# Depooling rewritten around a resident first feed-forward weight, with integer rounding in the mixing stage

**Trace summary.** The page is one execution under the profiler, slowest core; times in us unless marked ns, Lnnn a source line. Parts: engine busy times, 40 slices in busy tenths (PEclk is TensorE's granted clock), DMA queues, the critical chain, the costliest instruction groups (busy, mean ns, idle before and its releaser), DMA issues. The chain is left out here.

```text
span 2853.5 us, 46381 instructions
## 1 busy us (share of the span) xinstructions
PE 2588.1 (91%) x16298; PEld 2386.3 (84%) x16298; DVE 1720.0 (60%) x2707; ACT 1327.2 (47%) x2294; POOL 516.8 (18%) x767
## 2 busy tenths in 40 slices
PE   5849999698999999999999999999999777999279
PEld 3548888587999999999999999999999766989157
DVE  7656665434666666666675666666666555257842
ACT  3221111223555555555554555555555435358732
POOL 3211011000111111111211211111111255001600
PEclk8969999899999999999999999999999888999689
DMA  5261222235222223222223222222222062112411
GB/s 134 78 187 58 80 90 74 91 117 178 76 77 82 71 73 108 78 74 78 81 72 103 77 77 74 82 79 72 72 76 77 6 189 71 29 61 87 162 37 52
DMA packets 174621, 245.34 MB, mean 86 GB/s; under 512 B 10795, under 2 KB 139819, under 8 KB 174484
## 3 DMA queue, kind: packets, MB, share of 16 engines
q1 hardware_dynamic: 173332, 236.21, 28.1%
q10 hardware_dynamic: 1152, 7.34, 0.6%
HBM read 197.37 MB, written 46.14 MB: 85 GB/s over the span
## 5 line engine op out<-in xcount | busy, mean ns | idle before, releaser
L120 PE MATMUL psum<-p_wh,p_ch 128*125 128x256 f32 x1536 | 442.7, 288 | 0.9 <-DVE p_kt L1274 0.9
L121 PE MATMUL psum<-p_wl,p_ch 128*125 128x256 f32 x1536 | 431.7, 281 | 0.0
L122 PE MATMUL psum<-p_wh,p_cl 128*125 128x256 f32 x1536 | 431.7, 281 | 0.0
L120 PE MATMUL psum<-p_ch,p_wh 128*128 128x374 f32 (+1 forms) x1024 | 344.3, 336 | 11.4 <-DVE p_cl L1265 11.4
L1221 ACT ACTIVATE p_p<-psum,p_negm 112x751 f32<-112x751 f32 x256 | 225.0, 884 | 256.5 <-DVE p_negm L1293 256.5
L122 PE MATMUL psum<-p_ch,p_wl 128*128 128x374 f32 (+1 forms) x1024 | 343.9, 336 | 0.0
L121 PE MATMUL psum<-p_cl,p_wh 128*128 128x374 f32 (+1 forms) x1024 | 342.6, 335 | 0.0
L1274 DVE TENSOR_TENSOR p_kt<-psum,p_kt 64x376 fp32r<-64x376 f32 (+1 forms) x256 | 140.1, 547 | 262.1 <-ACT p_kt L1204 260.2
L1164 POOL TENSOR_TENSOR p_hold<-p_rinv 112x1 f32<-112x1 f32 x256 | 49.8, 195 | 1343.0 <-DVE p_rinv L1300 1343.0
L120 PEld LDWEIGHTS psum<-p_wh,p_ch 128*125 128x125 f32 x1536 | 285.4, 186 | 1.1 <-DVE p_kt L1274 1.1
L121 PEld LDWEIGHTS psum<-p_wl,p_ch 128*125 128x125 f32 x1536 | 285.9, 186 | 0.0
(11 more groups left out here) (262 smaller groups left out, 5921.4 us busy)
## 6 DMA issues: line engine op xcount, KB each, us to landing
kv_land<-in_ctx_t SPq DMA_DIRECT2D x256, 376.0 KB, 3.4
p_q<-scratch_qT SPq DMA_DIRECT2D x64, 224.0 KB, 3.7
p_wq<-in_w_q SPq DMA_DIRECT2D x24, 384.0 KB, 3.6
scratch_wdq<-p_wt SPq DMA_DIRECT2D x24, 384.0 KB, 2.6
p_xt<-scratch_x SPq DMA_DIRECT2D x10, 896.0 KB, 5.9
kv_wland<-in_wkv SPq DMA_DIRECT2D x8, 1024.0 KB, 10.8
p_ctxn<-in_ctx SPq DMA_DIRECT2D x8, 896.0 KB, 8.2
scratch_x<-p_xt SPq DMA_DIRECT2D x8, 896.0 KB, 4.8
```

Of the source, the lines that this page charges most:

```text
L120: nc.tensor.matmul(out, a_hi, b_hi, start=first, stop=False)
L121: nc.tensor.matmul(out, a_hi, b_lo, start=False, stop=False)
L122: return nc.tensor.matmul(out, a_lo, b_hi, start=False, stop=last)
```

**Old kernel.**

| what | before |
|---|---|
| median of 3 runs | 2851.17 us (2848.41 to 2854.47) |
| the profiled execution: its time, its span | 2855.63 us, 2853.5 us |
| TensorE, VectorE, ScalarE, GpSimd busy | 91%, 60%, 47%, 18% of the span |
| depooling: distance matrix of chunks 1, 2, 3 starts; last closing ends | 55.96, 83.92, 111.85; 143.01 us |
| depooling: one normalising pass of four tiles on VectorE (chunk 2), one comparison pass | 5.74 us, 3.29 us |
| feed-forward: first transfer issued, last part of W2 split | 148.93 us, 187.96 us |
| mixing stage: first rounding, last maximum ends | 2660.53 us, 2725.62 us |

**Reference program.**

```python
# x: (8, 224, 512), ctx: (8, 750, 1024); four blocks, each x = x + tanh(gate) * block(layernorm(x))
# 1 depooling: h = rmsnorm(y) * g_res;  out = h @ W_in.T + b_in + depool[plug]
#   depool: a decaying running sum over rmsnorm(ctx)[:, :, :512] * g_init
#   plug:   cumsum(boundary marks set at cumsum(patch_lens) - 1) - 1, clipped at 0
# 2 feed-forward: relu(y @ W1 + b1) @ W2 + b2          W1: 512 x 2048, W2: 2048 x 512
# 3 cross-attention to ctx, 16 heads (not touched here)
# 4 quantised feed-forward, inner width 1536; its end is the mixing stage:
gate = act_qdq(gate * sig)                # act_qdq: round(x / scale) clipped to 16 bits, times scale
o = act_qdq(gate * up)
out = o @ lpbq_dequant(w_down).T
```

**Patch.** The depooling gets W1 as a resident weight: its four quarters are loaded and split during the depooling, and the feed-forward stage loads and splits only W2 and finds its first chunk of rows already reloaded. The two bias products of each tile become one more row of the decay product. Normalising moves from VectorE to ScalarE, the comparison with the indices becomes narrow per-sequence compares in bf16, identity and index rows are built on VectorE, the transfers of the prologue are reordered, and rows are stored per tile. Some double buffers become single. In the mixing stage ScalarE writes rounded 32-bit integers, VectorE multiplies them as integers, and GpSimd does nothing there; VectorE takes over its splitting of the down weight.

```diff
--- before.py
+++ after.py
...
-def phase_depool(nc, psum, ident, tg, d):
+def phase_depool(nc, psum, ident, tg, w1, xring, x1_out, x1_in, d):
...
+        (wland,), (mh1, ml1, _) = m.shared([("wland", [P, KD, D], F32)],
+                                           [("mh1", [P, 2, CH], F32R), ("ml1", [P, 2, CH], F32R), ("pad", [P, 256], F32)])
+        mh, ml = (m.sb("mh0", [P, 2, CH], F32R), mh1), (m.sb("ml0", [P, 2, CH], F32R), ml1)
...
-        yh, yl = m.sb("yh", [P, 2, KD, CH], F32R), m.sb("yl", [P, 2, KD, CH], F32R)
+        yh, yl = m.sb("yh", [P, KD, CH], F32R), m.sb("yl", [P, KD, CH], F32R)
...
-                sp.dma_start(wland[:, :, :], d["w_in_t"].rearrange("(k p) n -> p k n", p=P)).then_inc(w_in, 16)
-                sp.dma_start(gres[:, :], d["g_res_cols"]).then_inc(w_in, 16)
+                load_ctx(0, 0)
...
+                sp.dma_start(gres[:, :], d["g_res_cols"]).then_inc(w_in, 16)
+                sp.dma_start(wland[:, :, :], d["w_in_t"].rearrange("(k p) n -> p k n", p=P)).then_inc(w_in, 16)
+                load_ctx(0, 1)
                 load_x(1)
                 load_x(2)
+                next_ctx(1)
+                load_w1(0)
                 for c in range(NC):
...
+                    for n in range(NT):
+                        sp.wait_ge(x_new, NT * c + n + 1)
+                        sp.dma_start(rows("x1", c, n), xs[c % RX][:, n, :]).then_inc(x_out, 16)
+                        if c + RX < NC:
...
+                        if n == 0 and c + 2 < NC:
+                            next_ctx(c + 2)
+                        if n == 1 and c + 1 < NC:
+                            load_w1(c + 1)
+                    if c == 2:
+                        sp.wait_ge(x_out, 16 * NT * (c + 1))
+                        sp.dma_start(xring[:, 0], d["x1"][0:CH, :].rearrange("(n p) d -> p n d", p=TT)).then_inc(x1_in, 16)
...
+                        act.wait_ge(tr_ready, NT * (c - 1) + n + 1)
+                    a(y[:, n, :], xs[c % RX][:, n, :], ACT.Identity, bias=nb[:, c % 2, n:n + 1],
+                      scale=rs[:, c % 2, n:n + 1]).then_inc(y_ready, 1)
...
+                    normalise(0, n)
+                act.wait_ge(w_in, 32)
+                for k in range(KD):
+                    a(wh[:, k, :], wland[:, k, :], ACT.Copy, scale=gres[:, k:k + 1]).then_inc(w_hi, 1)
...
+                act.wait_ge(b_hi, 1)
+                for i in (0, 2):
+                    act.dma_start(f(uh[TT:TT + 1, i, :]), f(bh[:, :])).then_inc(bias_in, 16)
+                act.wait_ge(b_lo, 1)
+                for i in (0, 2):
+                    act.dma_start(f(ul[TT:TT + 1, i, :]), f(bl[:, :])).then_inc(bias_in, 16)
...
+                for c in range(NC - 1):
+                    normalise(c + 1, 0)
+                    normalise(c + 1, 1)
+                    square(c + 1, 0)
+                    square(c + 1, 1)
+                    square(c + 1, 2)
+                    y_high(c + 1, 0)
+                    square(c + 1, 3)
+
+                    w1_high(c)
+                    y_high(c + 1, 1)
+                    normalise(c + 1, 2)
+                    u_high(c + 1, 0)
+                    u_high(c + 1, 1)
...
-                    yield
-                    dve.wait_ge(rstd_ready, c + 1)
-                    for n in range(NT):
-                        if c:
-                            dve.wait_ge(tr_ready, NT * (c - 1) + n + 1)
-                        v.tensor_scalar(y[:, n, :], x[:, n, :], mv[:, n, 0:1], rs[:, n:n + 1],
-                                        ALU.subtract, ALU.mult).then_inc(y_ready, 1)
-                    yield
...
                     for k in range(JC):
-                        v.tensor_tensor(eq[:, q % 2, k, :, :], tf[0:JP, :].unsqueeze(1).broadcast_to([JP, 2, S]),
-                                        idxT[:, k, 2 * q:2 * q + 2].unsqueeze(2).broadcast_to([JP, 2, S]), ALU.is_equal
-                                        ).then_inc(eq_ready, 1)
+                        for b in range(2):
+                            v.tensor_scalar(eq[:, k, b, :], tf16[0:JP, :], idxT[:, k, 2 * q + b:2 * q + b + 1], None,
+                                            ALU.is_equal).then_inc(eq_ready, 1)
...
+                def w1_low(j):
+                    dve.wait_ge(w1_hi, j + 1)
+                    v.tensor_tensor(w1_part(w1l, j), w1_part(w1raw, j), f(w1_part(w1h, j)), ALU.subtract).then_inc(w1_lo, 1)
...
-                    if c + 1 < NC:
-                        next(following)
+                    if more:
                         patch(c + 1)
                         distance(c + 1)
-                    for n in range(NT):
-                        if n:
...
+                        y_low(c + 1, 0)
+
+                    close(c, 1)
+                    if more:
+                        y_low(c + 1, 1)
+                    w1_low(c)
+                    if more:
+                        u_low(c + 1, 0)
+                        u_low(c + 1, 1)
+
+                    close(c, 2)
+                    if more:
+                        m_low(c + 1)
+                        y_low(c + 1, 2)
+                    if c + 2 < NC:
+                        norm(c + 2)
+
+                    close(c, 3)
+                    if more:
+                        y_low(c + 1, 3)
+                        u_low(c + 1, 2)
+                        u_low(c + 1, 3)
+                    if c + 2 < NC:
+                        equal(c + 2)
...
-                            three(nc, out, yh[:, par, kt, cols], yl[:, par, kt, cols], wh[:, kt, :], wl[:, kt, :],
-                                  kt == 0, False)
-                        nc.tensor.matmul(out, one_row[:, :], bh[:, :], start=False, stop=False)
-                        nc.tensor.matmul(out, one_row[:, :], bl[:, :], start=False, stop=False)
+                            three(nc, out, yh[:, kt, cols], yl[:, kt, cols], wh[:, kt, :], wl[:, kt, :], kt == 0, False)
                         pe.wait_ge(m_split, c + 1)
+                        pe.wait_ge(bias_in, 64)
...
-                            ins = three(nc, out, mh[:, par, g, cols], ml[:, par, g, cols],
-                                        uh[:, par, 2 * (n // 2) + g, :], ul[:, par, 2 * (n // 2) + g, :],
-                                        False, g == n % 2)
+                            k = TT + 1 if g == 0 else TT
+                            ins = three(nc, out, mh_[0:k, g, cols], ml_[0:k, g, cols],
+                                        uh[0:k, 2 * (n // 2) + g, :], ul[0:k, 2 * (n // 2) + g, :], False, g == n % 2)
...
-        NW, IW = 8, 4
-
-        w1h, (w1raw, w1l) = m.sb("w1h", [P, KD, FF0], F32R), m.landing("w1l", [P, KD, FF0])
+        nm = Normed(nc, m, psum, ident, d["x1"], xring, x1_in)
+        NW, IW = 4, 4
+        w1h, _, w1l = w1
...
+                    src = d["w2"][P * IW * j:P * IW * (j + 1), :]
+                    sp.dma_start(part(w2raw, j), src.rearrange("(k p) n -> p k n", p=P)).then_inc(w_in[j], 16)
+                sp.wait_ge(x1_out, 16 * NC * NT)
...
+                for n in range(NT):
+                    nm.hi(act, 0, 0, n)
                 for j in range(NW):
                     act.wait_ge(w_in[j], 16)
-                    nc.scalar.activation(part(high, j), part(raw, j), ACT.Copy).then_inc(w_hi, 1)
-                    if j == 0:
-                        for n in range(NT):
-                            nm.hi(act, 0, 0, n)
+                    nc.scalar.activation(part(w2h, j), part(w2raw, j), ACT.Copy).then_inc(w_hi, 1)
...
+                for n in range(NT):
+                    nm.lo(dve, 0, 0, n)
                 for j in range(NW):
                     dve.wait_ge(w_hi, j + 1)
...
-            @block.gpsimd
-            def _(pool):
-                for j in range(NI1):
-                    ut = u[:, j % RU, :]
-                    pool.wait_ge(u_scaled, j + 1)
-                    nc.gpsimd.tensor_scalar(ut, ut, -MAGIC, 1.0, ALU.add, ALU.mult).then_inc(u_whole, 1)
-                    if 4 <= j < 4 + WS:
-                        pool.wait_ge(w_hi, j - 3)
-                        nc.gpsimd.tensor_tensor(part(wl, j - 4), part(wraw, j - 4), f(part(wh, j - 4)), ALU.subtract
-                                                ).then_inc(w_lo, 1)
...
-                    nc.scalar.activation(ut, ut, ACT.Copy, bias=MAGIC, scale=iu[:, :]).then_inc(u_scaled, 1)
-                    nc.scalar.activation(g_[:, t, :], g_[:, t, :], ACT.Copy, bias=MAGIC, scale=i2[:, :]).then_inc(g_scaled, 1)
-                    if 3 <= j < 3 + WS:
-                        act.wait_ge(w_in[j - 3], 16)
-                        nc.scalar.activation(part(wh, j - 3), part(wraw, j - 3), ACT.Copy).then_inc(w_hi, 1)
+                    nc.scalar.activation(whole(g_[:, t, :]), g_[:, t, :], ACT.Copy, scale=i2[:, :]).then_inc(g_whole, 1)
+                    nc.scalar.activation(whole(ut), ut, ACT.Copy, scale=iu[:, :]).then_inc(u_whole, 1)
+                    if j < WS:
```

(158 more changed lines are left out.)

344 lines of the change are left out of this document (150 added, 194 removed).

**Effect.** Faster: a run takes 1.7% less time than it did.

| what | before | after |
|---|---|---|
| median | 2852.82 us (2848.41 to 2856.14, 4 runs) | 2802.37 us (2800.95 to 2805.05, 4 runs) |
| ratio | | 0.9825, 95% interval 0.9808 to 0.9842 |
| profiled execution: its time, its span | 2855.63 us, 2853.5 us | 2802.56 us, 2800.8 us |

The kernel became 1.75% faster. The first line of the page, before and after (columns: engine, busy us, share of the span, instructions, then the next engine): TensorE's busy time fell by 15.3 us and the span by 52.7 us, so TensorE stands still 37.4 us less. Of its busy time 14.3 us went between the first projection and the last closing (92.0 us before, 77.7 us after), where 32 bias products left.

A forecast was written before the change was run, and what follows sets the result against it. TensorE stands still at both ends, so savings there count in full, with VectorE pacing the depooling: 24 + 22 + 6 = 52 us, a few held back for order waits, giving 2802 us, range 2786 to 2822.

The forecast's parts named there:

- 3 us held back: Whole kernel: a few us of the 52 us sum kept back for order waits between single buffers.
- The depooling, 24 us by an earlier start and a shorter pace: Depooling: start near 24 us, 23 us a chunk instead of 28, ending near 119 us, 24 us earlier.
- VectorE is full, so work off it shortens the chunk: Depooling: full VectorE sets the 28 us chunk; with normalising on ScalarE and narrow compares it comes to about 21 us.
- the normalising pass, taken at 5.7 us: Depooling: a normalising pass was said to cost VectorE 5.7 us, moved to ScalarE by the change.
- The reordered transfers: Depooling prologue: reordered transfers let TensorE's first projection start near 24 us, against 34.89 us before.
- From the last closing to the first down product, 22 us: Feed-forward prologue: no reload and four weight parts make the 47 us stretch about 25 us, 22 us less.
- four transfers of W2: Feed-forward prologue: four transfers of 3.3 us with the last part's split end about 25 us behind the last closing.
- The mixing stage, 6 us: Mixing: without GpSimd, twelve pairs of 4.0 us and four splits of 1.7 us end near 2720 us, 6 us less.
- The strongest way to a slower kernel: Mixing and depooling: half-rate integer product and 35 us chunks eat the prologues' gain, giving 2857 us; slower 0.02.
- TensorE behind ScalarE's longer queue, at 35 us a chunk: Depooling, in the slower case: single buffers put TensorE behind ScalarE's longer queue at 35 us a chunk; slower 0.02.

**Why the prediction was right.**

The forecast was 2802 us and the kernel took 2802.37 us, against 2852.82 us before. Its sum was 24 us from the depooling, 22 us from the prologue of the feed-forward stage and 6 us from the mixing stage, with 3 us held back; the traces have 24.2, 20.3 and 7.1 us. The main cause of the outcome is that the stretches at both ends, where TensorE waits for the other engines and for transfers, became shorter: 44.5 of the 52.7 us between the profiled spans were gone at the first down product (189.05 us before, 144.58 us after), 8.8 us of them before the first projection, 15.4 us from there to the last closing and 20.3 us behind it. The mixing stage gave 7.1 us, and 1.1 us lie in stretches that vary by themselves. That the total is met within 0.4 us is luck: the middle alone varies by 5 us, and parts that missed made up for each other.

*The depooling, 24 us by an earlier start and a shorter pace.* The sum was right, its parts were each a little too good. The start was put at 24 us and came at 26.06 us, the pace at 23 us a chunk and is 24.0 us, against 28 us before. The 24.2 us are 8.8 us of start, 2.1 us to the distance matrix of chunk 1, 8.0 us in the two intervals behind it and 5.3 us from the last distance matrix to the last closing. The forecast did not price this last part by itself, and it made up for the later start and the slower pace. In it TensorE is busy throughout in both kernels (30.1 of 30.4 us before, 25.0 of 25.1 us after), and between a tile's projection and its decay products there were 0.97 us with the two bias products and are 0.23 us without: 0.74 us times six tiles, 4.4 of the 5.3 us. That the bias row alone gives this was not run.

*VectorE is full, so work off it shortens the chunk.* Right in kind: in the kernel before, VectorE waited in a full chunk for nothing of TensorE's, and TensorE 4.4 us for VectorE's normalised rows. The mis-sized term is the normalising pass, taken at 5.7 us. With the pass put back on VectorE alone a chunk took 26.0 us and the last closing came 4.8 us later: 2.0 us a chunk. The pass is 1.9 us of work stretched by GpSimd's products of the context, and when it leaves, the stretching passes on to two scans (1.14 us before, 2.21 to 3.20 us after) and the instruction behind them (0.39 to 1.32 us), and VectorE waits up to 1.9 us for a product of TensorE's. VectorE was put at about 21 us a chunk and is busy 21.9 and 22.7 us. The Trainium skill's "GPSIMD Engine Reference", section "Specifications", says that the two engines share their paths to SBUF and that VectorE's instructions with two inputs there, or in a two-port mode, contend; the traces agree for the scans, and for the mixing stage's products (4.86 us beside GpSimd, 2.02 us alone), while maxima with one input kept 2.02 us beside it. The normalising pass and the instruction behind the scans read one tile and were stretched too; in which mode they ran is shown by no run here.

*The reordered transfers.* The forecast gave them the credit for the earlier start. With the old order put back alone the first projection moved from 26.06 to 29.10 us, a third of what had been gained; the rest stays without it and belongs to the other changes of the prologue, none of which was run alone. One of them can be seen in the trace: in the kernel before, the second split of y waited on ScalarE behind a row scale that GpSimd had ready only at 32.24 us.

*From the last closing to the first down product, 22 us.* Measured 20.3 us, the stretch 26.5 us where 25 was said. The forecast had four transfers of W2 set it, at 3.3 us each, 13.2 us in all. In the profiled execution they do, and ScalarE waits 3.50 us for the last; but that term is mis-sized: from their first issue at 121.13 us to that split at 139.25 us there are 18.1 us. In two other executions with the same prologue the last part came earlier, nothing waited long for it, and the rows and the splits behind them set the stretch at 24.4 us: the transfers and the rows lie within some 2 us of each other. With W1 loaded and split there again (and TensorE's code kept as short) it took 36.7 us, so W1 early is worth 10 to 12 us there and costs 1.8 us in the depooling. With the first rows reloaded late it took 30.1 us, 3.5 to 5.6 us more. The 5 to 7 us that remain are what the awaited store and the joint effect make; they were not run alone.

*The mixing stage, 6 us.* Measured 7.1 us. In the kernel before, the twelve products took 37.7 us instead of 24.2 us; these 13.5 us are gone, and four splits of 1.75 us came in. The strongest way to a slower kernel had the integer product at half rate; it runs at 2.02 us, as the fp32 product did alone. With the splits back on GpSimd the stage took 59.4 us, 1.7 us less: it was the rounding passes together with the splits that were dear, not the splits alone. In the kernel before, products took 4.86 us beside both and 3.09 us or less beside rounding passes alone; with the splits alone on GpSimd they took 2.48 to 3.21 us.

```profile
2707.44 3.09 DVE L2006 SCALAR_TENSOR_TENSOR p_gate<-p_gate,all_y_all 128x1792 f32<-128x1792 f32 x1
```

*TensorE behind ScalarE's longer queue, at 35 us a chunk.* This other half of the slower way did not happen: ScalarE is up to 7 us idle for each chunk, waiting for GpSimd's row statistics, and what TensorE waits for is VectorE's comparison.

**What to carry to other kernels.**

Work that stands in an engine's order between two stages is worth most where the tensor engine stands still; here a transfer and a split moved there from a stage's start paid some 10 us for 2 us lent. Before an instruction of VectorE's is priced by its row, look at what GpSimd does beside it: here half or more of the stretched time did not leave with the instruction but fell on the next ones. And when an experiment moves a stage that it does not touch, look at the instruction transfers and at waits with no releaser before believing its sum.

**What the runs showed of the hardware.**

Thirty-two more waits in TensorE's program, in a loop that is over before the attention stage begins, made the stretch that holds that stage 53 us longer: TensorE stopped for up to 5.5 us at a time, 41.2 us by the trace's own count (4.4 us in the kernel after), its granted clock fell from 1.00 to 0.50 behind such a stop, its products took 18 us longer in all, and the instruction transfers of queue q8 rose from 72 to 128, at 16 KB each. With these waits made one, and one repeat of another left out, all of it was gone (72 transfers, two stops of 2.3 us or less): the products were the same, and what had changed is the length of TensorE's code ahead of the attention loop. The Trainium skill's "Runtime: NRT & Kernel Launch", section "Instruction fetch mechanics", says that code is brought in blocks of 16 KiB and that a branch taken out of the window that is held forces a fetch; the size of the transfers and the return of the stops within a loop agree. Where in the loop the block's border fell is not shown by any run here.
